# Feed-forward start: a peak over the partitions by two TensorE transposes, and a stage end that no longer waits for its last stores

## The chip, the cores and the metric

The kernel runs on one core of a Trainium2 chip. The core has five engines that run their own instruction streams and meet at semaphores: TensorE (PE; its weight loads are listed as PEld), VectorE (DVE), ScalarE (ACT), GpSimd (POOL) and SyncE (SP), whose queue issues nearly all DMAs here. The metric is the time of one execution on the device in microseconds; lower is better. Of a kernel that is run several times the median is given.

## What is computed

A decoder block on x of 16 batches by 224 positions by 512 channels, each part behind a layer norm: self-attention, cross-attention over 16 by 750 context rows, and a feed-forward part with quantised activations and weights. The change lies at the start of the feed-forward part, whose input is rounded to 16 bits with one scale for the whole tensor:

```python
def act_qdq(x):
    qmax = 2.0 ** (ACT_BITS - 1) - 1.0
    scale = jnp.maximum(jnp.max(jnp.abs(x)) / qmax, 1e-12)
    return jnp.clip(jnp.round(x / scale), -qmax - 1.0, qmax) * scale
...
x = act_qdq(x)
up = act_qdq(x @ lpbq_dequant(w_up).T)
gate = act_qdq(x @ lpbq_dequant(w_gate).T)
...
x = x + _L0_xattn_ref(ctx_1024, _layernorm(x, axis=-1), ...)
x = x + _L0_ffn_ref(_layernorm(x, axis=-1), ...)
```

The scale needs the largest magnitude of all of the normed x before a single element can be rounded. The weights are rounded to 4 bits with one scale for each block of 32 (`lpbq_dequant`), and are turned (transposed) on the chip.

## The kernel before

`build` calls four stages one after the other: `self_attention`, `query_projection`, `cross_attention`, `feed_forward`. Each stage is one or more blocks. In a block every engine has its own hand-written program, and at the end of a block all engines meet (the rows of line 996 are the end of cross-attention's block). A stage that took its semaphores from `semaphores` adds a second small block, in which SP clears them (line 64), with another meeting of all engines.

**Cross-attention** runs batch by batch. For each batch it makes the residual sum (`xout`, stored to the DRAM tensor x2 by `store`, line 1200) and its layer norm (`normal`, stored to xn by `store_normal`, line 1204). DVE keeps the running peak of |normal| for each partition in the SBUF tile `peak_x` (line 1578), which the feed-forward part reads. After the last batch SP waits until all stores of x2 and xn have landed (lines 1240 and 1241), and only then comes to the end of the block.

**Feed-forward, first block** (`gate_then_up`). The 28 tiles of x (128 rows each) are loaded from xn (`load_x`, line 2037), turned by PE into a PSUM bank (`turn_x`, line 1824), rounded by DVE to 16-bit integers (`quantise_x`, line 1927, which needs the scale r_x), and split into a high half by ACT (`high`, line 1867) and a low half by DVE (`low`, line 1935). A weight tile is loaded (`load_w`, line 2042), DVE takes its block scales (`scales`, lines 1940 to 1942), POOL divides by them (`divide`, line 2023), ACT rounds (`round_steps`, line 1871), DVE multiplies back (`values`, line 1947), PE turns it (`turn_w`, line 1832), ACT and DVE split it (lines 1877 and 1953). A product (`product`, lines 75 to 77) is twelve matmuls: 168 of them, n = 0 to 167, first all gate products, then all up products. The first one needs four finished x tiles and one finished weight tile.

The order on each engine is written out by one loop over n from -5 to the end, so a step that waits holds up everything behind it on its engine. The start of it, as far as the prediction uses it:

- SP: load weights 0 and 1, x tiles 0 to 3, weights 2 and 3; then x tiles 4 and 5, each as soon as a tile has been turned.
- PE: turn x tiles 0 and 1, then (n = -3) tile 2, (n = -2) weight 0 and tile 3, (n = -1) weight 1, then product 0.
- POOL: wait for `x_peak`, reduce `s.peak` over the partitions with `partition_all_reduce` into `s.whole` (line 2027), then `divide(0)`, `divide(1)` and so on; after the last weight one more such reduction for the gate's peak (line 2031).
- DVE: reduce `peak_x` to one number for each partition (line 1981), `scales(0)`, then wait for `x_whole` and work out the scale (`unit_scale`, lines 1695 to 1699), `quantise_x(0)`; n = -4: `scales(1)`, `low(0)`, `quantise_x(1)`; n = -3: `values(0)`, `scales(2)`, `low(1)`, `quantise_x(2)`; and so on.
- ACT: n = -4: `round_steps(0)`, `high(0)`; n = -3: `round_steps(1)`, `high(1)`; and so on.

**The later blocks**, `product_peaks` and `down_product`, each begin with a `partition_all_reduce` as well (lines 2158 and 2279). `down_product` reads x2 for the last residual sum.

Of the kernel before, what the change touches and what calls it, by code (L numbers as in the profile page):

```python
# [39 lines left out]
def wait(eng, sem, value):  # L40

    if isinstance(value, int) and value <= 0:
        return
    eng.wait_ge(sem, value)
# [932 lines left out]
KVW = KVH * XD  # L977


def cross_attention(nc, ident, ctx_t, qn, x1, wkv_t, wo_t, norm_w, x2, xn, peak_x, NB=BATCH):  # L980

# [12 lines left out]
    with semaphores(nc) as new_semaphore, ExitStack() as ctx:  # L996
# [6 lines left out]
        def sem(name):  # L1003
            return new_semaphore("b_" + name)
# [41 lines left out]
        piece_bank = [ctx.enter_context(nc.psum_tensor(f"b_piece{i}", [P, 512], F32)) for i in range(2)]  # L1046

        w_in = sem("w_in")
        res_in, x2_out = sem("res_in"), sem("x2_out")
        c_in = [sem(f"c_in{i}") for i in range(2)]  # L1050
        q_in = [sem(f"q_in{i}") for i in range(4)]
        c_high, c_low = sem("c_high"), sem("c_low")
# [12 lines left out]
            sem("recip_done"), sem("attn_done"), sem("attn_high"), sem("attn_low"))  # L1065
        wo_done, wo_read = sem("wo_done"), sem("wo_read")
        n_var_done, n_root_done, n_refined = sem("n_var_done"), sem("n_root_done"), sem("n_refined")
        n_done, n_peaked, n_out = sem("n_done"), sem("n_peaked"), sem("n_out")
        own_dve, own_act = sem("own_dve"), sem("own_act")

        U = 8
# [109 lines left out]
        @block.sync  # L1181
        def _(sp):
            def load_ctx(b, n):
                wait(sp, c_low, at(b, CT, n - 1))
                sp.dma_start(craw[n % 2][:, :, :], ctx_t[b, n]).then_inc(c_in[n % 2], 16)

            def load_q(b, n):

                wait(sp, qt_done, at(b, 8, n - 3))
                for twice in range(2):  # L1190
                    for h in range(2):
                        sp.dma_start(q2[n % 4][:, :, h, twice, :], q_v[b, :, :, 2 * n + h, :]).then_inc(q_in[n % 4], 16)

            def load_residual(b):
                wait(sp, wo_read, at(b - 1, 4, 2))
                sp.dma_start(xres[:, :, :], x1_v[b]).then_inc(res_in, 16)

            def store(b):
                sp.wait_ge(wo_read, at(b, 4, 4))
                sp.dma_start(x2_v[b], xout[:, :, :]).then_inc(x2_out, 16)  # L1200

            def store_normal(b):
                sp.wait_ge(n_done, at(b, 1, 1))
                sp.dma_start(xn_v[b], normal[:, :, :]).then_inc(n_out, 16)

            def slot(b, u, front, back):
                if u == 3 and back:
                    store(b - 1)
                if u == 4 and back:
                    store_normal(b - 1)  # L1210
                if u == 3:
                    load_residual(b)
                if front:
                    for n in CTX_LOADS.get(u, ()):
                        load_ctx(b + 1, n)
                for ahead, n in Q_LOADS.get(u, ()):
                    if ahead == 0:
                        load_q(b, n)
                    elif front:
                        load_q(b + 1, n)  # L1220

            def front0():
                for half in range(2):
                    for i, w in enumerate(norm_w):
                        sp.dma_start(weights[half * XD:(half + 1) * XD, i:i + 1], w.rearrange("(d o) -> d o", o=1)).then_inc(w_in, 16)
                for n in range(2):
                    load_ctx(0, n)
                for n in range(4):
                    load_q(0, n)
                for n in range(2, CT):  # L1230
                    load_ctx(0, n)
                for n in range(4, 7):
                    load_q(0, n)

            def last():
                store(NB - 1)
                store_normal(NB - 1)

            steps(sp, front0, slot, last)
            sp.wait_ge(x2_out, 16 * NB)  # L1240
            sp.wait_ge(n_out, 16 * NB)

        @block.tensor
        def _(pe):
# [429 lines left out]
class Scalars:  # L1674


    def __init__(self, ctx, nc):
        def sb(name, n=1):
            return ctx.enter_context(nc.sbuf_tensor("s_" + name, [P, n], F32))

        self.peak_g, self.peak_u = sb("peak_g", NU), sb("peak_u", NU)
        self.peak_p, self.peak_o = sb("peak_p", NPAIR), sb("peak_o", NPAIR)
        self.peak, self.whole, self.unit, self.inv = sb("peak", 2), sb("whole", 2), sb("unit"), sb("inv")
        self.s_x, self.r_x = sb("s_x"), sb("r_x")
        self.s_g, self.r_g = sb("s_g"), sb("r_g")
        self.s_u, self.r_u = sb("s_u"), sb("r_u")
        self.s_p, self.r_p = sb("s_p"), sb("r_p")
        self.s_o, self.r_o = sb("s_o"), sb("r_o")
# [26 lines left out]
        return [self.place(f"{name}_{h}", offset + i * size, shape, F32R) for i, h in enumerate(("high", "low"))]  # L1715


def gate_then_up(nc, arena, ident, sem, xn, peak_x, w_gate, w_up, w_down, wg, wu, wd_dram, held, s, g_dram, u_dram, p_dram):

    NS = 2 * NU  # L1720
    XS, GRING, PRING, WRING, BRING = 4, 3, 3, 4, 2
# [37 lines left out]
    w_scaled, w_divided, w_rounded, w_valued = sem("g_w_scaled"), sem("g_w_divided"), sem("g_w_rounded"), sem("g_w_valued")  # L1759
    w_turned, w_high, w_low = sem("g_w_turned"), sem("g_w_high"), sem("g_w_low")  # L1760
    prod_done, copied, peaked = sem("g_prod"), sem("g_copied"), sem("g_peaked")
    x_peak, x_whole, g_peak, g_whole, scaled_g = sem("g_x_peak"), sem("g_x_whole"), sem("g_g_peak"), sem("g_g_whole"), sem("g_scaled")
    gq_dve, gq_act, sig_done, steps_done, p_done, p_peaked = (
        sem("g_gq_dve"), sem("g_gq_act"), sem("g_sig"), sem("g_steps"), sem("g_p"), sem("g_p_peaked"))
    own_dve = sem("g_own_dve")
# [46 lines left out]
    with ExitStack() as ctx:  # L1812
# [6 lines left out]
        def _(pe):  # L1819
# [15 lines left out]
            def product(n):  # L1835
# [11 lines left out]
                                     k == 0, k == KD - 1)  # L1847
                m.then_inc(prod_done, 1)

            for t in range(2):  # L1850
                turn_x(t)
            for n in range(-AHEAD, NS):
# [69 lines left out]
        def _(dve):  # L1922
# [56 lines left out]
                                  apply_absolute_value=True).then_inc(p_peaked, 1)  # L1979

            dve.tensor_reduce(s.peak[:, 0:1], peak_x[:, :], AX.X, ALU.max).then_inc(x_peak, 1)
            for n in range(-AHEAD, LAST):
                for w in weights_at(n, 4):
                    low_weight(w)
# [4 lines left out]
                if n < NS:  # L1989
                    t = tile_at(n, 2)  # L1990
                    if t is not None:
                        low(t)
                    if n >= 0:
                        peak(n)
                    if n == -AHEAD:
                        dve.wait_ge(x_whole, 1)
                        unit_scale(own, dve, s, 0, (None, 1.0), s.s_x, s.r_x)
                    t = tile_at(n, 1)
                    if t is not None and t < TILES:
                        quantise_x(t)  # L2000
# [17 lines left out]
        @block.gpsimd  # L2018
        def _(pool):
            def divide(w):  # L2020
                r = w % WRING
                pool.wait_ge(w_scaled, w + 1)
                pool.tensor_tensor(raw[r][:, :, :], raw[r][:, :, :], inv[r][:, :, None].broadcast_to([P, NB_BLOCK, WBLOCK]),
                                   ALU.mult).then_inc(w_divided, 1)

            pool.wait_ge(x_peak, 1)
            pool.partition_all_reduce(s.whole[:, 0:1], s.peak[:, 0:1], P, MAXIMUM).then_inc(x_whole, 1)
            for w in range(NW):
                divide(w)
            pool.wait_ge(g_peak, 1)  # L2030
            pool.partition_all_reduce(s.whole[:, 0:1], s.peak[:, 0:1], P, MAXIMUM).then_inc(g_whole, 1)

        @block.sync
        def _(sp):
            def load_x(t):
                wait(sp, x_turned, t - XS + 1)
                sp.dma_start(xs[t % XS][:, :], xn_v[t]).then_inc(x_in[t % XS], 16)

            def load_w(w):
# [176 lines left out]
                product_and_peak(m)  # L2216


def down_product(nc, arena, sem, keep, wd, wd_in, s, u_dram, p_dram, x2, out):

    LRING, QRING = 4, 2
    x2_v = x2.rearrange("b s d -> (b s) d").rearrange("(t p) d -> t p d", p=P)
# [20 lines left out]
    with ExitStack() as ctx:  # L2243
# [4 lines left out]
        def _(sp):  # L2248
# [4 lines left out]
            def load(i):  # L2253
# [4 lines left out]
                wait(sp, uq_done, i - LRING + 1)  # L2258
                sp.dma_start(u[slot][:, :], u_dram[c, f]).then_inc(u_in[slot], 16)

            for t in range(3):
                load_x(t)
            for i in range(LRING):
# [99 lines left out]
                add(t)  # L2363


def feed_forward(nc, ident, x2, w_gate, w_up, w_down, xn, peak_x, wd_dram, g_dram, u_dram, p_dram, out):

    with ExitStack() as ctx:
        s = Scalars(ctx, nc)
# [6 lines left out]
        wd = [arena.place(f"wd_{h}", at_ * KB, [P, FT, D], F32R) for h, at_ in (("high", 48), ("low", 24))]  # L2376
        keep = [arena.place(f"keep_{nm}", (96 + 12 * i) * KB, [P, FT * CHUNK], I16) for i, nm in enumerate("pu")]
        with semaphores(nc) as sem:
            gate_then_up(nc, arena, ident, sem, xn, peak_x, w_gate, w_up, w_down, wg, wu, wd_dram, held, s, g_dram, u_dram, p_dram)
        with semaphores(nc) as sem:  # L2380
            wd_in = sem("wd_in")
            product_peaks(nc, arena, sem, held, keep, wd, wd_dram, wd_in, s, u_dram, p_dram)
            down_product(nc, arena, sem, keep, wd, wd_in, s, u_dram, p_dram, x2, out)


def build(nc, t):
# [7 lines left out]
                              for n in ("gate", "up", "gated")]  # L2394
    with nc.sbuf_tensor("ident", [P, P], F32) as ident, nc.sbuf_tensor("peak_x", [P, NQ], F32) as peak_x, semaphores(nc) as lasting:
        q_out = [lasting(f"q_out{i}") for i in range(2)]
        eye = ident[:, :]
        self_attention(nc, eye, t["x"], t["wqkv_t"], t["self_wo_t"], t["theta_base"], t["log_xi"], t["pi_gate"], t["e_gate"], x1)
        query_projection(nc, eye, x1, t["wq_t"], qn, q_out)
        cross_attention(nc, eye, t["ctx_t"], qn, x1, t["wkv_t"], t["cross_wo_t"], (t["q_norm_w"], t["k_norm_w"]), x2, xn, peak_x[:, :])  # L2400
        feed_forward(nc, eye, x2, t["w_gate"], t["w_up"], t["w_down"], xn, peak_x[:, :], wd, g_dram, u_dram, p_dram, t["out"])


# [31 lines left out]
```

## Time and profile before

| | us |
|---|---|
| median of three runs | 3553.93 (3552.66 to 3557.46) |
| the profiled execution, its own time | 3556.92 |
| its span, first to last instruction | 3555.2 |
| cross-attention's last store issued (SP, line 1204) | at 2655.98 |
| first instruction of the feed-forward part (SP, line 2042) | at 2659.93 |
| first product of the feed-forward part (PE, line 75) | at 2687.94 |

All times inside the execution are counted from the first instruction. PE is busy 89% of the span, DVE 68%, ACT 55%, POOL 37%. The profile page has the whole execution; the timeline lists instructions in the order of time with the idle time of the engine ahead of each in brackets and what ended it; the view of a line lists all its instructions, sequencer instructions too, which do not count as busy.

### The profile page before, as it was taken

How to read it: one execution, taken by the hardware profiler on the slowest of the kernel's cores; microseconds unless marked ns; L12 is line 12 of the kernel's file. 1: busy time of each engine (PE TensorE's matmuls, PEld its weight loads, DVE VectorE, ACT ScalarE, POOL GpSimd, SP SyncE). 2: the span in 40 equal slices, each digit the busy share in tenths (PEclk: the TensorE clock that was granted, in tenths of full speed). 3: DMA queues.
4: the chain of work that ended last, by engine and by line, in shares of the span. 5: the costliest groups of instructions: out<-in, count | busy, mean ns of one | idle time of the engine just before them, and what ended most of it. 6: DMA issues, size and time to landing. Idle time of an engine off the chain costs nothing. (4 is left out here: it accounts for less than half of the span.)

```text
span 3555.2 us, 57869 instructions
## 1 busy us (share of the span) xinstructions
PE 3155.0 (89%) x17440; PEld 2310.9 (65%) x17440; DVE 2411.4 (68%) x4449; ACT 1938.0 (55%) x4484; POOL 1310.6 (37%) x1170
## 2 busy tenths in 40 slices
PE   6999999879589999999999999999978999980699
PEld 4777777657456666666666666666646887770587
DVE  7888888657456667666666766666756656776753
ACT  4777777635345555445555545555533335767763
POOL 3333333323345555555555555555532110000000
PEclk9999999989789999999999999999988999995899
DMA  1111111123311121111111112111014456879674
GB/s 64 38 37 32 31 31 31 32 98 131 112 46 49 37 53 44 44 48 49 51 36 49 46 42 50 48 51 38 23 44 136 141 176 204 278 267 374 229 258 150
DMA packets 285235, 328.74 MB, mean 92 GB/s; under 512 B 137648, under 2 KB 162224, under 8 KB 284336
## 3 DMA queue, kind: packets, MB, share of 16 engines
q1 hardware_dynamic: 280208, 306.24, 28.1%
q0 software_dynamic: 4896, 20.97, 1.5%
q8 instruction: 55, 0.90, 0.1%
q14 instruction: 76, 0.62, 0.1%
HBM read 213.88 MB, written 113.25 MB: 92 GB/s over the span
## 5 line engine op out<-in xcount | busy, mean ns | idle before, releaser
L1636 POOL TENSOR_TENSOR b_summed<-b_summed,b_expo 125x448 f32<-125x448 f32 x512 | 615.6, 1202 | 351.4 <-ACT b_expo L1412 327.3
L1516 DVE TENSOR_REDUCE b_neg_max<-b_max 112x1 fp32r<-112x750 f32 x512 | 480.7, 939 | 384.1 <-PE b_max L1303 380.4
L1412 ACT ACTIVATE b_expo<-b_score 125x448 f32<-125x448 f32 x768 | 405.5, 542 | 505.6 <-PE b_score L1323 494.2
L1337 PE MATMUL b_pv<-b_expo,b_v 125*64 125x224 f32 x3072 | 346.9, 361 | 0.0
L1303 PE MATMUL b_max<-b_k_split,b_q_twice 128*112 128x512 f32 (+1 forms) x1024 | 299.3, 374 | 42.3 <-DVE b_neg_max L1516 40.8
L1323 PE MATMUL b_score<-b_q_twice,b_k_split 128*125 128x448 f32 x768 | 298.6, 389 | 35.5 <-ACT b_expo L1412 35.1
L711 POOL TENSOR_TENSOR a_prob<-a_prob,a_inv_total 112x448 f32<-112x448 f32 (+1 forms) x128 | 164.8, 1309 | 348.2 <-DVE a_inv_total L637 348.2
L1323 PE MATMUL b_score<-b_q_max,b_k_max 128*125 128x448 f32 x768 | 281.0, 366 | 0.0
L1337 PEld LDWEIGHTS b_pv<-b_expo,b_v 125*64 125x64 f32 x3072 | 197.9, 136 | 114.4 <-issue 61.2
L1303 PEld LDWEIGHTS b_max<-b_k_split,b_q_twice 128*112 128x112 f32 x1024 | 146.4, 176 | 182.5 <-DVE b_neg_max L1516 112.8
L75 PE MATMUL d_prod<-f_wd_high,f_d_ot_high 128*128 128x512 f32 x336 | 132.8, 395 | 126.0 <-DVE f_d_ot_low L2336 126.0
L498 ACT ACTIVATE a_prob<-a_prob,a_neg_max 112x112 f32<-112x112 f32 (+1 forms) x512 | 214.7, 422 | 3.1 <-DVE a_inv_total L637 1.7
L1323 PEld LDWEIGHTS b_score<-b_q_twice,b_k_split 128*125 128x125 f32 x768 | 143.3, 187 | 80.7 <-ACT b_expo L1412 51.9
L75 PE MATMUL b_piece<-b_wkv_high,b_cpair_high 128*125 128x512 f32 x384 | 154.5, 402 | 40.7 <-POOL b_cpair_low L1617 38.3
L1636 POOL TENSOR_TENSOR b_summed<-b_expo 125x448 f32<-125x448 f32 x128 | 146.1, 1141 | 106.8 <-ACT b_expo L1412 106.7
L1884 ACT ACTIVATE f_g_out<-g_prod 128x512 f32<-128x512 f32 x156 | 92.8, 595 | 165.0 <-PE g_prod L77 164.2
L1383 ACT ACTIVATE b_kv<-b_piece 125x512 f32<-125x512 f32 x96 | 57.4, 598 | 223.5 <-PE b_piece L77 223.5
L75 PE MATMUL a_shared<-a_wqkv_high,a_xnt_high 128*112 128x512 f32 x384 | 159.6, 416 | 15.3 <-DVE a_wqkv_low L646 8.7
L1623 POOL TENSOR_TENSOR b_square<-b_kv 125x256 f32<-125x256 f32 x96 | 59.0, 615 | 268.6 <-ACT b_kv L1383 154.3
L75 PEld LDWEIGHTS d_prod<-f_wd_high,f_d_ot_high 128*128 128x128 f32 x336 | 63.4, 189 | 143.7 <-issue 123.0
L77 PE MATMUL a_shared<-a_wqkv_low,a_xnt_high 128*112 128x512 f32 x384 | 153.2, 399 | 0.0
L76 PE MATMUL a_shared<-a_wqkv_high,a_xnt_low 128*112 128x512 f32 x384 | 152.4, 397 | 0.0
(304 smaller groups left out, 8494.1 us busy)
## 6 DMA issues: line engine op xcount, KB each, us to landing
b_q<-qn SPq DMA_DIRECT2D x512, 56.0 KB, 2.0
b_craw<-in_ctx_t_dram SPq DMA_DIRECT2D x96, 250.0 KB, 2.7
gate<-f_g_out SPq DMA_DIRECT2D x84, 256.0 KB, 2.1
f_g_in<-gate SPq DMA_DIRECT2D x42, 512.0 KB, 3.9
up<-f_g_out SPq DMA_DIRECT2D x72, 256.0 KB, 2.3
f_o_u<-up SPq DMA_DIRECT2D x36, 512.0 KB, 8.7
f_d_p<-gated SPq DMA_DIRECT2D x72, 256.0 KB, 4.3
f_d_u<-up SPq DMA_DIRECT2D x72, 256.0 KB, 4.5
```

Source lines behind the costliest of these rows:

```text
L75: pe.matmul(out, sh, mh, start=start, stop=False)
L76: pe.matmul(out, sl, mh, start=False, stop=False)
L77: return pe.matmul(out, sh, ml, start=False, stop=stop)
L498: act.activation(prob[g][:, h, c], prob[g][:, h, c], ACT.Exp, bias=neg_max[:, q, h:h + 1], scale=SCALE, accum_out=total[:, q, h:h + 1]).th ...
L711: pool.tensor_tensor(pr[:, :, c0:c1], pr[:, :, c0:c1], inv_total[:, q, :, None].broadcast_to([TQ, GH, c1 - c0]), ALU.mult).then_inc(prob_d ...
L1303: m = pe.matmul(max_bank[0:TQ, c0:c1], q_twice[:, h, q * TQ:(q + 1) * TQ], k_split[:, j, c0:c1], start=True, stop=True)
L1323: m = pe.matmul(bank, keys[:, j, cols], queries[:, 2 * u:2 * u + 2, :].rearrange("p h t -> p (h t)"), start=i == 0, stop=i == 1)
L1337: m = pe.matmul(pv_bank[u % 2][h * XD:(h + 1) * XD, 0:SEQ], v[:, t, j, :], expo[place(u, t)][:, h * SEQ:(h + 1) * SEQ], start=t == 0, stop ...
L1412: act.activation(expo[place(u, t)][:, :], score_bank[t % 2][0:CW, 0:2 * SEQ], ACT.Exp).then_inc(exp_done, 1)
L1516: dve.tensor_reduce(neg_max[:, s:s + 1], max_bank[0:TQ, 0:CTX], AX.X, ALU.max, negate=True).then_inc(max_done, 1)
L1636: pool.tensor_tensor(summed[u % 2][:, :], first_[:, :], second[:, :], ALU.add).then_inc(summed_done, 1)
L1884: act.activation(out_of(n), prod_bank[n % 4][:, :], ACT.Copy).then_inc(copied, 1)
```

## The change

Two things change. First, the peak over the partitions at the start of the feed-forward part is no longer made by POOL. PE turns the 128 by 1 column of peaks into a row in PSUM, DVE takes the maximum of that row and writes it 128 times into a new one-partition row `s.row`, PE turns this row into a column, and DVE copies the column to `s.whole`; the scale is then worked out at once, ahead of `scales(0)`, where it stood behind it. Second, cross-attention's SP no longer waits for the last stores of x2 and xn; the two semaphores now belong to `build`, and the waits move to the readers: to the x tiles of the last batch (tiles 26 and 27) in `load_x`, and to the start of `down_product` for x2.

```diff
 def cross_attention(...):
...
             steps(sp, front0, slot, last)
-            sp.wait_ge(x2_out, 16 * NB)
-            sp.wait_ge(n_out, 16 * NB)
...
 class Scalars:
+        self.row = ctx.enter_context(nc.sbuf_tensor("s_row", [1, P], F32))
...
 def gate_then_up(...):
         @block.tensor
+            pe.wait_ge(x_peak, 1)
+            pe.transpose(w_bank[0][0:1, 0:P], s.peak[:, 0:1], ident).then_inc(x_row_in, 1)
+            pe.wait_ge(x_row, 1)
+            pe.transpose(w_bank[1][:, 0:1], s.row[:, :], ident[0:1, 0:1]).then_inc(x_whole, 1)
             for t in range(2):
                 turn_x(t)
...
         @block.vector
             dve.tensor_reduce(s.peak[:, 0:1], peak_x[:, :], AX.X, ALU.max).then_inc(x_peak, 1)
+            dve.wait_ge(x_row_in, 1)
+            own.done(dve.tensor_reduce(s.whole[0:1, 0:1], w_bank[0][0:1, 0:P], AX.X, ALU.max))
+            dve.tensor_copy(s.row[:, :], s.whole[0:1, 0:1].broadcast_to([1, P])).then_inc(x_row, 1)
+            dve.wait_ge(x_whole, 1)
+            own.done(dve.tensor_copy(s.whole[:, 0:1], w_bank[1][:, 0:1]))
+            unit_scale(own, dve, s, 0, (None, 1.0), s.s_x, s.r_x)
             for n in range(-AHEAD, LAST):
...
-                    if n == -AHEAD:
-                        dve.wait_ge(x_whole, 1)
-                        unit_scale(own, dve, s, 0, (None, 1.0), s.s_x, s.r_x)
...
         @block.gpsimd
-            pool.wait_ge(x_peak, 1)
-            pool.partition_all_reduce(s.whole[:, 0:1], s.peak[:, 0:1], P, MAXIMUM).then_inc(x_whole, 1)
             for w in range(NW):
                 divide(w)
...
         @block.sync
             def load_x(t):
                 wait(sp, x_turned, t - XS + 1)
+                if (t + 1) * P > (BATCH - 1) * SEQ:
+                    sp.wait_ge(n_out, 16 * BATCH)
                 sp.dma_start(xs[t % XS][:, :], xn_v[t]).then_inc(x_in[t % XS], 16)
...
 def down_product(...):
+            sp.wait_ge(x2_out, 16 * BATCH)
             for t in range(3):
                 load_x(t)
```

## Rows read from the trace of the kernel before

**Rows 1.** The page: span, PE busy in 40 slices (tenths), end chain by engine.

```profile
span 3555.2 us, 57869 instructions
...
PE   6999999879589999999999999999978999980699
...
PE 6%; DVE 1%; issue 0%; ACT 0%; POOLq 0%
```

**Rows 2.** Timeline, 2655.9 to 2662.8: start us, length us, engine, line, operation, [idle before].

```profile
2655.98 0.32 SPq L1204 DMA_DIRECT2D xn<-b_normal  x1
...
2659.93 0.83 SPq L2042 DMA_DIRECT2D f_g_raw<-in_w_gate_dram  x2
2659.99 0.15 DVE L1981 TENSOR_REDUCE s_peak<-peak_x 128x1 f32<-128x2 f32 x1 [2.59 <-PEq L64]
2660.81 1.85 SPq L2037 DMA_DIRECT2D f_g_xs<-xn  x4
...
2662.71 0.69 DVE L1940 TENSOR_REDUCE f_g_scale<-f_g_raw 128x16 f32<-128x512 f32 x1 [2.57 <-DMA f_g_raw<-in_w_gate_dram]
```

**Rows 3.** Waits of SP, 2640 to 2700: waiter, awaited, total us, times, longest.

```profile
SPq L1241 <- DMA xn<-b_normal: 2.8, 1, 2.8
```

**Rows 4.** Line 996: operation, count, ns min/median/max, first and last start.

```profile
L996 DVEq DRAIN  x1: 199/199/199, 2657.3 to 2657.3; - x1
```

**Rows 5.** Timeline, 2665 to 2688.

```profile
2665.16 0.72 PEld L1824 LDWEIGHTS g_turn<-ident,f_g_xs 128*128 128x128 f32 x4 [15.66 <-DMA f_g_xs<-xn]
...
2666.31 1.43 SPq L2037 DMA_DIRECT2D f_g_xs<-xn  x2
2667.95 0.38 POOL L2027 PARTITION_ALL_REDUCE s_whole<-s_peak  x1 [30.98 <-issue]
2668.39 0.06 DVE L1695 MEMSET s_unit<- 128x1 f32 x1 [4.50 <-POOL s_whole L2027]
...
2669.37 0.75 DVE L1927 TENSOR_SCALAR f_g_xq<-g_turn,s_r_x 128x512 int16<-128x512 f32 x1
...
2670.96 0.25 DVE L1942 RECIPROCAL f_g_inv<-f_g_scale 128x16 f32<-128x16 f32 x1
2675.47 2.05 POOL L2023 TENSOR_TENSOR f_g_raw<-f_g_raw,f_g_inv 128x512 f32<-128x512 f32 x2 [7.14 <-issue]
2676.54 0.63 ACT L1871 ACTIVATE f_g_steps<-f_g_raw 128x512 int16<-128x512 f32 x1 [20.59 <-POOL f_g_raw L2023]
2677.08 0.61 ACT L1867 ACTIVATE f_g_xt_high<-f_g_xq 128x512 fp32r<-128x512 int16 x1
...
2677.72 0.69 DVE L1935 TENSOR_TENSOR f_g_xt_low<-f_g_xq,f_g_xt_high 128x512 fp32r<-128x512 int16 x1 [6.51 <-ACT f_g_xt_high L1867]
...
2687.94 0.80 PE L75 MATMUL g_prod<-f_g_xt_high,f_wg_high 128*128 128x512 f32 x1 [4.01 <-DVE f_g_xt_low L1935]
```

**Rows 6.** Lines 2027, 2023, 2031 and 729: POOL's sequencer instructions, and one idle time.

```profile
L2027 POOLq MODIFY_POOL_CONFIG  x2: 11/14/16, 2660.2 to 2660.2; - x2
...
L2023 POOLq MODIFY_POOL_CONFIG  x2: 83/83/83, 2668.3 to 2668.3; - x2
...
L2031 POOLq MODIFY_POOL_CONFIG  x2: 11/11/11, 2936.8 to 2936.8; - x2
...
L729 POOLq MODIFY_POOL_CONFIG  x2: 11/11/11, 1.3 to 1.3; - x2
...
  issue: 8.4, 1
```

**Rows 7.** Timeline of DVE, 2951 to 2952.

```profile
2951.71 0.24 DVE L2003 TENSOR_REDUCE s_peak<-s_peak_g 128x1 f32<-128x84 f32 x1
```

**Rows 8.** A small matmul of cross-attention, by its tile.

```profile
L1310 PE MATMUL b_piece<-b_eye,b_neg_max x128: 361/367/536, 1006.1 to 2624.0; 112*4 112x448 f32 x128
```

**Rows 9.** Windows: us, busy us (count) of PE, PEld, DVE, ACT, POOL, granted PE clock, DMA.

```profile
2640.60:2646.60 6.00, 5.46 (x12) 3.48 (x12) 0.49 (x1) 0.00 (x0) 0.00 (x0) 0.54 0.00 0
...
2687.90:2693.80 5.90, 5.86 (x15) 4.59 (x16) 2.46 (x5) 0.96 (x2) 1.94 (x2) 0.50 0.01 3
...
2694.00:2720.00 26.00, 26.00 (x137) 21.70 (x135) 23.59 (x47) 13.93 (x26) 6.95 (x6) 1.00 0.61 176
...
2900.00:2950.00 50.00, 49.75 (x234) 40.83 (x233) 27.44 (x48) 18.79 (x34) 4.77 (x5) 1.00 0.50 159
```

More of the change, by code:

```diff
@@ L977, with cross_attention @@
 KVW = KVH * XD
-def cross_attention(nc, ident, ctx_t, qn, x1, wkv_t, wo_t, norm_w, x2, xn, peak_x, NB=BATCH):
+def cross_attention(nc, ident, ctx_t, qn, x1, wkv_t, wo_t, norm_w, x2, xn, peak_x, x2_out, n_out, NB=BATCH):
     q_v = qn.rearrange("b (q p) (h d) -> b p q h d", p=TQ, d=XD)
@@ L1048, in cross_attention @@
         w_in = sem("w_in")
-        res_in, x2_out = sem("res_in"), sem("x2_out")
+        res_in = sem("res_in")
         c_in = [sem(f"c_in{i}") for i in range(2)]
@@ L1067, in cross_attention @@
         n_var_done, n_root_done, n_refined = sem("n_var_done"), sem("n_root_done"), sem("n_refined")
-        n_done, n_peaked, n_out = sem("n_done"), sem("n_peaked"), sem("n_out")
+        n_done, n_peaked = sem("n_done"), sem("n_peaked")
         own_dve, own_act = sem("own_dve"), sem("own_act")
@@ L1715, in pair, with gate_then_up @@
         return [self.place(f"{name}_{h}", offset + i * size, shape, F32R) for i, h in enumerate(("high", "low"))]
-def gate_then_up(nc, arena, ident, sem, xn, peak_x, w_gate, w_up, w_down, wg, wu, wd_dram, held, s, g_dram, u_dram, p_dram):
+def gate_then_up(nc, arena, ident, sem, xn, n_out, peak_x, w_gate, w_up, w_down, wg, wu, wd_dram, held, s, g_dram, u_dram, p_dram):
     NS = 2 * NU
@@ L1761, in gate_then_up @@
     prod_done, copied, peaked = sem("g_prod"), sem("g_copied"), sem("g_peaked")
-    x_peak, x_whole, g_peak, g_whole, scaled_g = sem("g_x_peak"), sem("g_x_whole"), sem("g_g_peak"), sem("g_g_whole"), sem("g_scaled")
+    x_peak, x_row_in, x_row, x_whole, g_peak, g_whole, scaled_g = sem("g_x_peak"), sem("g_x_row_in"), sem("g_x_row"), sem("g_x_whole"), sem("g_g_peak"), sem("g_g_whole"), sem("g_scaled")
     gq_dve, gq_act, sig_done, steps_done, p_done, p_peaked = (
@@ L2216, in _, with down_product @@
                 product_and_peak(m)
-def down_product(nc, arena, sem, keep, wd, wd_in, s, u_dram, p_dram, x2, out):
+def down_product(nc, arena, sem, keep, wd, wd_in, s, u_dram, p_dram, x2, x2_out, out):
     LRING, QRING = 4, 2
@@ L2363, in _, with feed_forward @@
                 add(t)
-def feed_forward(nc, ident, x2, w_gate, w_up, w_down, xn, peak_x, wd_dram, g_dram, u_dram, p_dram, out):
+def feed_forward(nc, ident, x2, x2_out, w_gate, w_up, w_down, xn, n_out, peak_x, wd_dram, g_dram, u_dram, p_dram, out):
     with ExitStack() as ctx:
@@ L2378, in feed_forward @@
         with semaphores(nc) as sem:
-            gate_then_up(nc, arena, ident, sem, xn, peak_x, w_gate, w_up, w_down, wg, wu, wd_dram, held, s, g_dram, u_dram, p_dram)
+            gate_then_up(nc, arena, ident, sem, xn, n_out, peak_x, w_gate, w_up, w_down, wg, wu, wd_dram, held, s, g_dram, u_dram, p_dram)
         with semaphores(nc) as sem:
@@ L2382, in feed_forward @@
             product_peaks(nc, arena, sem, held, keep, wd, wd_dram, wd_in, s, u_dram, p_dram)
-            down_product(nc, arena, sem, keep, wd, wd_in, s, u_dram, p_dram, x2, out)
+            down_product(nc, arena, sem, keep, wd, wd_in, s, u_dram, p_dram, x2, x2_out, out)
 def build(nc, t):
@@ L2396, in build @@
         q_out = [lasting(f"q_out{i}") for i in range(2)]
+        x2_out, n_out = lasting("x2_out"), lasting("n_out")
         eye = ident[:, :]
@@ L2399, in build @@
         query_projection(nc, eye, x1, t["wq_t"], qn, q_out)
-        cross_attention(nc, eye, t["ctx_t"], qn, x1, t["wkv_t"], t["cross_wo_t"], (t["q_norm_w"], t["k_norm_w"]), x2, xn, peak_x[:, :])
-        feed_forward(nc, eye, x2, t["w_gate"], t["w_up"], t["w_down"], xn, peak_x[:, :], wd, g_dram, u_dram, p_dram, t["out"])
+        cross_attention(nc, eye, t["ctx_t"], qn, x1, t["wkv_t"], t["cross_wo_t"], (t["q_norm_w"], t["k_norm_w"]), x2, xn, peak_x[:, :], x2_out, n_out)
+        feed_forward(nc, eye, x2, x2_out, t["w_gate"], t["w_up"], t["w_down"], xn, n_out, peak_x[:, :], wd, g_dram, u_dram, p_dram, t["out"])
 def kernel(**inputs):
```

## The prediction, made before the changed kernel ran

> **What bounds the kernel now.** I read the page first, then the timeline at the seam between cross-attention and the feed-forward part, then the views of single lines, which show sequencer instructions too. In the page the reader sees PE at 9 tenths in most slices and a dip where the two stages meet, slices 30 and 31 of 40 [rows 1]. The end chain accounts for about 7% of the span only [rows 1]; it says nothing of this seam, so the seam has to be followed.
>
> Followed back from the first product at 2687.94, the seam is one chain of waits. DVE, back to back from `low(0)` at 2677.72 on, delivers the four x tiles and the first weight, and PE waits for its last `low` [rows 5]. `low(0)` itself ended an idle time of 6.51 us and was released by ACT's `high(0)` at 2677.08. ACT had stood 20.59 us at `round_steps(0)`, which stands ahead of it and waits for POOL's `divide(0)` at 2675.47 [rows 5]. So POOL sets the time here, though the divide takes a microsecond.
>
> Why was POOL late? Its reduction ran at 2667.95 for 0.38 us, and the first divide 7.14 us behind its end, both behind idle time marked "issue", which is no wait that the profile knows [rows 5]. The view of the lines fills it in: a MODIFY_POOL_CONFIG pair belongs to line 2027 at 2660.2, 7.75 us ahead of the reduction, and another to line 2023 at 2668.3, 7.17 us ahead of the divide [rows 6]. The same instruction at the kernel's start, line 729 at 1.3, is followed by 8.4 us of "issue" [rows 6]. I read this as POOL changing to another set of operations and back, 7 to 8 us each way. The reduction of 0.38 us thus costs POOL about 15 us, and its divide was ready at 2663.9 or so, when DVE had the first block scales (1.2 us from 2662.71 [rows 2]).
>
> Ahead of that stands the seam itself. SP's wait at line 1241 took 2.8 us, from the end of the store's issue at 2656.3 to 2659.1 [rows 2, 3], while DVE, the last engine to finish its work, drained from 2657.3 for 0.2 us, to 2657.5 [rows 4]. First feed-forward issue: 2659.93, 0.8 us behind SP's release [rows 2].
>
> **The seam's wait (removed).** The last to arrive is now DVE at 2657.5 in place of SP at 2659.1 (my reading is 2659.15). The 0.8 us of the two meetings stay. SP's first load moves from 2659.93 to about 2658.3, DVE's first reduction from 2659.99 to 2658.35: 1.65 us earlier. All eight first loads move with it, as they stand in SP's order unchanged: weight 0, seen by DVE at 2662.71 [rows 2], at 2661.05; x tile 0, seen by PE at 2665.16 [rows 5], at 2663.5. The new waits cost nothing: a store lands some 3 us behind its issue, and tiles 26 and 27 are the last of 28 to be loaded, `down_product` later still. Without that cover SP would hold up every load and store queued behind the wait for what is left of those 3 us.
>
> **The peak by PE and DVE (added).** On the path of DVE: its reduction 0.15 [rows 2], a transpose, a reduction of a row, a copy, a transpose, a copy, and `unit_scale`, which takes 0.98 from 2668.39 to 2669.37 [rows 5]. No row shows so small a transpose; the nearest is the matmul of line 1310, 0.36 to 0.54 us [rows 8]. Small DVE operations take 0.06 to 0.25 [rows 5]. A hand-over between engines took 0.06 (POOL's end at 2668.33 to DVE's 2668.39 [rows 5]). Low end: 0.15 + 2 x 0.36 + 3 x 0.06 + 0.98 = 2.0. High end: 0.15 + 2 x 0.54 + 3 x 0.25 + 0.98 + 5 x 0.06 = 3.3. I take 3.2, since PE comes from idle. The scale is then ready at 2661.55, half a microsecond behind weight 0; `scales(0)`, queued behind it, runs to 2662.8. Queued behind PE's two transposes are the turns of x, but tile 0 lands only at 2663.5. So the addition costs nothing: its cover is the landing of x tile 0, and it is gone once the peak takes more than about 5.1 us (2664.6 for the turned tile, less 1.2 for `scales(0)`, less 2658.35).
>
> **POOL's reduction (removed), and what is late next.** POOL last ran the same kind of operation (tensor-tensor) in cross-attention, so its divide follows `scales(0)` at once: 2662.8 to 2663.9, rounding on ACT to 2664.5. Next is x tile 0: it lands at 2663.5; SP's follow-up load shows it turned at 2666.25 before, 1.1 us behind its landing [rows 5], so 2664.6 now. `quantise_x(0)` starts at 2664.65. From its start to the end of `scales(1)` DVE took 1.84 us (2669.37 to 2671.21 [rows 5]), so DVE is free at 2666.5, and `high(0)` (0.61 [rows 5]) is done on ACT by 2666.1. `low(0)` starts at 2666.5, where it was 2677.72: **11.2 us earlier**. From there to the first product DVE stood back to back for 10.2 us; the second divide, the last thing of that stretch that was done beforehand in the old run, now falls at 2666.5 to 2667.9, and its rounding and `high(1)` end at 2669.0, before DVE wants it (2669.4). First product: about 2676.7.
>
> **Does the shift reach the end?** PE is busy 26.00 of 26 us from 2694 on and 49.75 of 50 at 2900 [rows 9], so nothing there catches up, and the later blocks start from events of this one. The second reduction, line 2031, keeps its change of operations: MODIFY_POOL_CONFIG at 2936.8, peak to be reduced at 2951.95 [rows 6, 7]. 15 us of cover for a change of 7 to 8.4: hidden, as now.
>
> **The clock.** From 2687.9 to 2693.8 PE ran at 0.50, the 1.2 GHz level, and at 1.00 (2.4 GHz) from 2694; at 2640.6 it was the same for 6 us behind a short idle time [rows 9]. The work ahead of the first product keeps its distances, so I take no change. Bounds: all of it at the higher level would save half of 5.9, 2.9 us; a rise one microsecond later costs 0.5.
>
> **Sum.** Against the profiled run: 3556.92 (span 3555.2 and 1.7 around it) less 11.2 is 3545.7. That run lies 3.0 above the median of 3553.93, so the forecast against the median is 3542.7.
>
> **The rivals.**
> (a) POOL still pays one change ahead of its first divide, at the head of the block. 2658.5 + 7.2 to 7.75 gives 2666.0; divide, rounding and `high(0)` to 2668.3; `low(0)` at 2668.4: 9.3 earlier, 3544.6. For it: line 2023 has such a pair. Against: it stands behind another operation set.
> (b) The 15 us are no property of the reduction but of POOL's start in this block. Then divide(0) moves by the 1.65 us alone, and the time is 3552.3, within the bound. Against: the pairs carry the lines of the two operations, and the second comes 0.05 us behind the reduction's end [rows 5, 6].
> The Trainium skill, GPSIMD Engine Reference, section 4.1 (Engine selection), speaks for keeping POOL: it names GPSIMD for a reduction along partitions. By that rule alone (0.38 us of work against 3.2 us) the swap loses, and what is left is the seam, case (b). The trace weighs against it with 7.75 and 7.17 us around those 0.38. Section 2.1 (Instruction dispatch) of that page puts a freshly loaded kernel's code load at approximately 6 µs; the trace agrees in kind, with more.
> (c) Slower: the peak's path of five hand-overs between PE and DVE is itself the stall. It is free up to 5.1 us, takes back what the rest brings at 5.1 + 11.2 = 16.3 us, 3.3 us a hand-over, and at 4.5 us each (22.5 us and 3.2 of work, 9.4 over that point) the time is 3553.93 + 9.4 = 3563.3. Against: hand-overs of 0.06.
> (d) The shift is partly given back, by a later wait that I didn't see: half of it gives 3548.3.
>
> **How the numbers follow.** Forecast 0.82; (a) 0.05; (b) 0.05; (c) 0.03; (d) 0.05. About 0.2% (7 us) is what a measurement of this kernel can tell from no change. Forecast and (a) lie beyond it (11.2 and 9.3), though medians move by some 2 us, so 0.02 of them goes to no difference: faster 0.85, within 0.2% 0.12 with (b) and (d), slower 0.03. Range: from 3542.7 down by the clock's 2.9 and 2 of scatter to 3538, up by (a)'s 1.9 and as much scatter, to 3547.
>
> **What would show it.** No MODIFY_POOL_CONFIG ahead of line 2023 and the first divide at 2664 or earlier; SP's first load near 2658.3; the scale ready by 2662; first `low` near 2666.5, first product near 2676.7; the pair of line 2031 still there and hidden. It would be wrong if POOL's first divide still stood behind "issue", if the peak took over 5 us, or if x tile 0 landed later than 2664.

## The result, and the profile after

| | before | after |
|---|---|---|
| median of 7 runs, us | 3553.93 (3551.94 to 3557.46) | 3541.57 (3539.36 to 3546.40) |
| ratio to before, 95% interval | | 0.9965 (0.9955 to 0.9975) |
| span of the profiled execution, us | 3555.2 | 3539.9 |

The kernel became 0.35% faster, 12.4 us (8.9 to 16.0 by the interval). The spans differ by 15.3 us, more than the medians; 2.2 us of that lie ahead of the place where the change begins. A better measure of the seam lies inside one profile: the distance from the end of DVE's last work in cross-attention (its update of `peak_x`) to what follows. These are the rows of it before that were not shown yet, from the timeline:

```profile
2657.24 0.16 DVE L1578 TENSOR_TENSOR peak_x<-peak_x,b_n_peak 112x2 f32<-112x2 f32 x1
...
2697.55 0.47 PE L75 MATMUL g_prod<-f_g_xt_high,f_wg_high 128*128 128x512 f32 x1
```

and this is the seam of the changed kernel, same view (lines 1850 and 1852 are the new transposes, 1984 to 1989 DVE's part of the peak, 1694 to 1698 the scale; answers to [rows 2, 5]):

```profile
2653.81 0.32 SPq L1204 DMA_DIRECT2D xn<-b_normal  x1
...
2655.07 0.16 DVE L1576 TENSOR_TENSOR peak_x<-peak_x,b_n_peak 112x2 f32<-112x2 f32 x1
2655.88 0.83 SPq L2048 DMA_DIRECT2D f_g_raw<-in_w_gate_dram  x2
2655.94 0.15 DVE L1984 TENSOR_REDUCE s_peak<-peak_x 128x1 f32<-128x2 f32 x1 [0.71 <-PEq L64]
...
2656.15 0.37 PE L1850 MATMUL g_wturn<-ident,s_peak 128*1 128x128 f32 x1 [8.35 <-DVE s_peak L1984]
2656.56 0.28 DVE L1986 TENSOR_REDUCE s_whole<-g_wturn 1x1 f32<-1x128 f32 x1 [0.47 <-PE g_wturn L1850]
...
2656.88 0.21 DVE L1987 COPY s_row<-s_whole 1x128 f32<-1x128 f32 x1
...
2657.15 0.26 PE L1852 MATMUL g_wturn<-ident,s_row 1*128 1x1 f32 x1 [0.62 <-DVE s_row L1987]
2657.45 0.16 DVE L1989 COPY s_whole<-g_wturn 128x1 f32<-128x1 f32 x1 [0.36 <-PE g_wturn L1852]
...
2658.40 0.21 DVE L1698 TENSOR_SCALAR s_r_x<-s_inv,s_unit 128x1 f32<-128x1 f32 x1
2658.80 0.69 DVE L1943 TENSOR_REDUCE f_g_scale<-f_g_raw 128x16 f32<-128x512 f32 x1 [0.18 <-DMA f_g_raw<-in_w_gate_dram]
...
2660.06 1.05 POOL L2029 TENSOR_TENSOR f_g_raw<-f_g_raw,f_g_inv 128x512 f32<-128x512 f32 x1 [25.26 <-DVE f_g_inv L1945]
...
2660.63 3.14 PE L1823 MATMUL g_turn<-ident,f_g_xs 128*128 128x128 f32 x12 [3.22 <-DMA f_g_xs<-xn]
...
2661.78 0.75 DVE L1930 TENSOR_SCALAR f_g_xq<-g_turn,s_r_x 128x512 int16<-128x512 f32 x1 [1.81 <-PE g_turn L1823]
...
2663.54 0.63 DVE L1938 TENSOR_TENSOR f_g_xt_low<-f_g_xq,f_g_xt_high 128x512 fp32r<-128x512 int16 x1
...
2673.88 0.79 PE L75 MATMUL g_prod<-f_g_xt_high,f_wg_high 128*128 128x512 f32 x1 [4.01 <-DVE f_g_xt_low L1938]
...
2682.78 0.47 PE L75 MATMUL g_prod<-f_g_xt_high,f_wg_high 128*128 128x512 f32 x1
```

The reader is to see three things. POOL's first divide has "DVE" in its brackets, not "issue": it follows the block scales at once. The view of its line names no other cause ahead of any of the 36 divides, and no MODIFY_POOL_CONFIG:

```profile
L2029 POOL TENSOR_TENSOR f_g_raw<-f_g_raw,f_g_inv x36: 1047/1049/1369, 2660.1 to 2920.8; 128x512 f32<-128x512 f32 x36
...
  DVE f_g_inv L1945: 247.4, 36
```

DVE's `quantise_x(0)` (line 1930) now waits for PE's turn of x tile 0, and that for a DMA. And from DVE's last work the first load is 0.65 us away (2.53 before), the first product 18.65 (30.54), the third product, where PE has reached its steady pace, 27.55 (40.15). So 12.6 us were won by the third product, and 13.1 by the end of the span, 884.7 against 897.8 us away. The way from the third product to the end is less steady: it took 857.1 to 859.6 us in the 14 profiles of this document, with no order by kernel. In two more profiles of the changed kernel 12.7 and 10.6 us are left at the end. So no large part was given back; a loss of 1 or 2 us would not show.

The one pair of MODIFY_POOL_CONFIG that the first block of the feed-forward part still has is that of the gate's peak, as before 15 us ahead of its use (the view of line 2035, answer to [rows 6]):

```profile
L2035 POOLq MODIFY_POOL_CONFIG  x2: 11/14/16, 2922.0 to 2922.1; - x2
L2035 POOL PARTITION_ALL_REDUCE s_whole<-s_peak x1: 380/380/380, 2937.3 to 2937.3; - x1
```

### The profile page after: what moved, and what is told of

It is laid out like the page before. It is cut to its first block and busy times, and to the rows that moved or that the text cites. A ratio compares the mean times of both kernels' runs of the same rounds, so it can differ in the third digit from the quotient of the medians.

```text
span 3539.9 us, 57871 instructions
## 1 busy us (share of the span) xinstructions
PE 3152.7 (89%) x17442; PEld 2309.4 (65%) x17442; DVE 2410.7 (68%) x4452; ACT 1937.1 (55%) x4484; POOL 1308.3 (37%) x1169
## 5 line engine op out<-in xcount | busy, mean ns | idle before, releaser
L75 PE MATMUL a_shared<-a_wqkv_high,a_xnt_high 128*112 128x512 f32 x384 | 159.2, 414 | 15.3 <-DVE a_wqkv_low L646 9.3
L76 PE MATMUL b_piece<-b_wkv_high,b_cpair_low 128*125 128x512 f32 x384 | 152.2, 396 | 0.0
```

What stands on the lines that cost most here:

```text
L75: pe.matmul(out, sh, mh, start=start, stop=False)
L76: pe.matmul(out, sl, mh, start=False, stop=False)
```

## The experiments

Distances are from the end of DVE's last work in cross-attention, in the profile of each run. No kernel leaves out or changes a part of the computation; some do work whose result nobody reads. Each ratio is to the kernel before as it ran beside that kernel on the same chip, where its median lay between 3553.93 and 3557.92 us; medians of different rows are not to be compared.

| kernel | median us | ratio to before (95%) | x tile 0 on PE | first product | third product |
|---|---|---|---|---|---|
| before | 3553.93 | | 7.77 | 30.54 | 40.15 |
| after, first | 3541.57 | 0.9965 (0.9955 to 0.9975) | 5.40 | 18.65 | 27.55 |
| after, again | 3543.06 | 0.9966 (0.9954 to 0.9978) | 5.39 | 18.64 | 27.39 |
| after, third | 3543.68 | 0.9963 (0.9949 to 0.9976) | 6.68 | 19.92 | 28.10 |
| e1 seam only | 3553.71 | 0.9993 (0.9984 to 1.0002) | 5.62 | 29.09 | 37.95 |
| e2 peak only | 3545.03 | 0.9969 (0.9959 to 0.9980) | 7.44 | 20.69 | 29.53 |
| e3 idle reduction | 3553.95 | 0.9999 (0.9990 to 1.0008) | 5.45 | 27.78 | 37.39 |
| e7 early change | 3547.04 | 0.9976 (0.9967 to 0.9985) | 5.58 | 21.68 | 30.43 |
| e4 trip twice | 3550.23 (one run) | | 5.31 | 19.50 | 27.79 |
| e4 trip six times | 3551.38 | 0.9987 (0.9978 to 0.9996) | 9.94 | 25.40 | 34.39 |
| e5 x first | 3543.67 | 0.9966 (0.9952 to 0.9979) | 3.42 | 18.73 | 27.19 |
| e8 ACT rounds | 3542.69 | 0.9965 (0.9953 to 0.9977) | 5.73 | 17.48 | 26.84 |
| e9 and fillers | 3540.70 | 0.9956 (0.9942 to 0.9969) | 5.49 | 17.24 | 25.68 |
| e10 more fillers | 3543.41 | 0.9955 (0.9941 to 0.9968) | 5.44 | 17.20 | 24.04 |

**The two halves (e1, e2).** e1 takes the change back in PE, DVE and POOL; e2 takes it back in cross-attention:

```diff
# e1_seam_only
-            pe.wait_ge(x_peak, 1)
-            pe.transpose(w_bank[0][0:1, 0:P], s.peak[:, 0:1], ident).then_inc(x_row_in, 1)
...
+            pool.wait_ge(x_peak, 1)
+            pool.partition_all_reduce(s.whole[:, 0:1], s.peak[:, 0:1], P, MAXIMUM).then_inc(x_whole, 1)
             for w in range(NW):
                 divide(w)
# e2_peak_only
             steps(sp, front0, slot, last)
+            sp.wait_ge(x2_out, 16 * NB)
+            sp.wait_ge(n_out, 16 * NB)
```

> The changed kernel once more, beside its two halves on the same chip. Measured from the end of cross-attention's last work (DVE's line that updates peak_x): first load 0.65 us behind it, first product 18.7 us behind it, as in its first profile (before: 2.5 and 30.5). Time about 12 us under the kernel before.

> Only the second half of the change: the waits for the last stores go to the readers, POOL makes the peak as before. Theory (POOL's two changes of operations bound the seam): the first load comes 0.65 us behind DVE's last work in place of 2.5, the whole chain through POOL moves with it, first product 28.6 us behind DVE's last work; time 1.9 us under the kernel before, 3552, which the interval can't tell from it. Rival (the wait for the stores was the larger part): most of the 12 us, 3543.

> Only the first half: the peak by PE and DVE, SP waits for the last stores as before. Theory: no MODIFY_POOL_CONFIG before the first divide, first load 2.5 us behind DVE's last work, x tile 0 sets the time, first product 20.5 us behind DVE's last work (18.7 + 1.9); time 10 us under the kernel before, 3544. Rival (seam): 3552.

To the third product, e1 wins 2.2 us, e2 10.6; together 12.8, the whole change 12.6 (12.8 and 12.0 in its other two profiles). By time e1 can't be told from the kernel before, e2 can. So the two halves add up within that scatter, and some five sixths lie in the peak. At the first product e1 wins 1.45 us, not 1.9: from POOL's first pair to its divide it took 15.7 us there (2657.9 to 2673.59) and 15.3 before. The rival that the stores were the larger part falls.

**What in the reduction is dear (e3, e7).** e3 leaves the changed kernel as it is and lets POOL make a reduction that nobody uses. e7 goes the other way: POOL keeps the true reduction, as in e1, but a needless one at the end of cross-attention takes the first change of operations into POOL's idle time:

```diff
# e3_idle_reduce, on the changed kernel
+            pool.wait_ge(x_peak, 1)
+            pool.partition_all_reduce(s.whole[:, 1:2], s.peak[:, 0:1], P, MAXIMUM).then_inc(x_spare, 1)
             for w in range(NW):
                 divide(w)
# e7_early_switch, on e1, end of cross-attention's POOL program
+                pool.memset(early[:, 0:1], 0.0).then_inc(early_set, 1)
+                pool.wait_ge(early_set, 1)
+                pool.partition_all_reduce(early[:, 1:2], early[:, 0:1], P, MAXIMUM).then_inc(early_done, 1)
```

> The changed kernel with POOL's reduction put back ahead of its divides, into a scalar that nobody reads and nobody waits for. Theory (a change of operations each way, 7.8 and 7.2 us, which only the divides behind it feel): MODIFY_POOL_CONFIG pairs at both lines, first divide 15.5 us behind the line that makes s.peak (2671.4 where it was 2660.1), first low half and first product some 10 us later than in the changed kernel, time 3551.7. Rival 1 (only the first change is dear): first divide 8 us behind, product 3 us later, 3544. Rival 2 (POOL's reduction was late because something waited for its result): no loss, 3541.6.

> POOL keeps the reduction as in the kernel with the seam alone, and makes one more of the same kind, on a tile of zeros that nobody reads, at the end of its program in cross-attention, where it has nothing to do for 20 us. Theory (each change of operations is paid where POOL meets it): the first change now lies in that idle time, the true reduction has no pair ahead of it and runs 1.1 us behind DVE's last work, the divide's pair and 7.0 to 7.8 us stand behind it, first divide at 8.9 us, low(0) at 11.3, first product at 21.7 us in place of 29.1; time 3544.6. Rival 1 (a block's first reduction always pays): 29. Rival 2 (only the change to the reduction costs): 18.7, 3541.6.

Of e3 (line 2034 is the idle reduction, line 2030 the divide), first the views of the two lines, then POOL's timeline:

```profile
L2034 POOLq MODIFY_POOL_CONFIG  x2: 11/14/16, 2656.2 to 2656.2; - x2
...
L2030 POOLq MODIFY_POOL_CONFIG  x2: 83/83/83, 2663.6 to 2663.6; - x2
```

```profile
2663.25 0.38 POOL L2034 PARTITION_ALL_REDUCE s_whole<-s_peak  x1 [28.40 <-issue]
2670.58 2.05 POOL L2030 TENSOR_TENSOR f_g_raw<-f_g_raw,f_g_inv 128x512 f32<-128x512 f32 x2 [6.96 <-issue]
```

The same of e7 (line 1655 is the early reduction, 2034 the true one, 2030 the divide):

```profile
L1655 POOLq MODIFY_POOL_CONFIG  x2: 11/14/16, 2636.8 to 2636.9; - x2
...
L2030 POOLq MODIFY_POOL_CONFIG  x2: 83/83/83, 2657.4 to 2657.5; - x2
```

```profile
2642.84 0.38 POOL L1655 PARTITION_ALL_REDUCE b_early<-b_early  x1 [6.19 <-issue]
2657.13 0.35 POOL L2034 PARTITION_ALL_REDUCE s_whole<-s_peak  x1 [13.92 <-DVE s_peak L1988]
2665.38 2.05 POOL L2030 TENSOR_TENSOR f_g_raw<-f_g_raw,f_g_inv 128x512 f32<-128x512 f32 x2 [7.89 <-DVE f_g_inv L1949]
```

In e3 the scale is on time and nobody waits for POOL's result, and still the first product is 9.1 us later than in the changed kernel (expected 10; the two changes took 7.0 us each, at the short end). By time it can't be told from the kernel before (0.9999); in the distances 2.8 us are left at the first product, where e1, with the seam alone, has 1.45. In e7 the true reduction has no pair of its own and runs 0.97 us behind DVE's last work; what is left is the change back. Its first product, 21.68 us, is the expected 21.7. Read the divide's brackets in e7 with care: they name DVE, whose block scales were ready some 4 us earlier; the pair at 2657.45, 7.9 us ahead, tells the cause. So the reduction is cheap and each change of operations is dear, 6.0 to 7.9 us in these runs, and it is paid by whatever POOL does next. What POOL does in that time no run shows.

**The cover of the peak (e4).** The round trip through PE and DVE, twice and six times over:

```diff
+            for i in range(2):                      # 6 in the other kernel
+                dve.wait_ge(x_row_in, i + 1)
...
+                own.done(dve.tensor_copy(s.whole[:, 0:1], w_bank[1][:, 0:1]))
+                dve.sem_inc(x_again, 1)
             unit_scale(own, dve, s, 0, (None, 1.0), s.s_x, s.r_x)
```

> The changed kernel with the round trip of the peak (transpose, reduction, copy, transpose, copy) made twice over, on the same data. One trip takes 1.5 us in the changed kernel. Theory (cover of the peak: the landing of x tile 0, some 2 us of idle time on DVE ahead of quantise_x(0)): the scale is ready 1.5 us later and the block scales with it, low(0) moves by 0.2 us at most, first product 18.7 to 18.9 us behind DVE's last work of cross-attention. Rival (c) (the peak's path sets the time): 20.2 us.

> The same with the round trip made six times over: 7.5 us more. Theory: the cover of 2 us is used up and the rest is paid once; scale ready at 11 us behind DVE's last work, first divide 1.3 us behind that, low(0) 6.1 us later than in the changed kernel, first product at 24.7 us; time 6 us above the changed kernel, 3548. Rival (c): all 7.5. Rival (the peak is hidden at any length, the chain through POOL sets the time): no change, 3541.6.

A trip takes 1.56 us. One more cost 0.85 in the first product, not the 0.2 at most that I expected; five more (7.8 us) cost 6.75, expected 6. So there is a cover, of 0.7 us (1.56 less 0.85) to 1.05 (7.8 less 6.75), less than I had reckoned. The timelines of the two show why (line 2035 is the divide, 1942 the low half):

```profile
2669.55 1.05 POOL L2035 TENSOR_TENSOR f_g_raw<-f_g_raw,f_g_inv 128x512 f32<-128x512 f32 x1 [0.99 <-DVE f_g_inv L1949]
...
2669.78 1.37 DVE L1942 TENSOR_TENSOR f_g_xt_low<-f_g_xq,f_g_xt_high 128x512 fp32r<-128x512 int16 x1 [0.31 <-ACT f_g_xt_high L1874]
```

```profile
2672.11 1.05 POOL L2035 TENSOR_TENSOR f_g_raw<-f_g_raw,f_g_inv 128x512 f32<-128x512 f32 x1 [0.61 <-DVE f_g_inv L1949]
...
2672.71 1.00 DVE L1942 TENSOR_TENSOR f_g_xt_low<-f_g_xq,f_g_xt_high 128x512 fp32r<-128x512 int16 x1 [0.68 <-ACT f_g_xt_high L1874]
```

With the trip made twice, `quantise_x(0)` is not late: it still waits for x tile 0. But `low(0)` waits for ACT first (0.31 us: the later divide makes ACT's rounding late, and `high(0)` stands behind it), and then it takes 1.37 us in place of 0.63, beside POOL's second divide. Less the 0.21 by which `values(0)`, now clear of POOL, is shorter (0.67 in place of 0.88), that makes the 0.85. It ends at 2671.15, 0.55 us behind the end of that divide (2670.60); with six trips at 2673.71, again 0.55 behind its divide's 2673.16.

**What binds next (after, third; e5).** The third profile of the changed kernel is a test that came by itself: its x tile 0 reached PE 1.28 us later than in the first, and its first product came 1.27 later.

```profile
2664.99 3.14 PE L1823 MATMUL g_turn<-ident,f_g_xs 128*128 128x128 f32 x12 [4.50 <-DMA f_g_xs<-xn]
...
2678.23 0.79 PE L75 MATMUL g_prod<-f_g_xt_high,f_wg_high 128*128 128x512 f32 x1 [4.01 <-DVE f_g_xt_low L1938]
```

> The changed kernel, as the measure for the two versions beside it: first product 18.7 us behind DVE's last work of cross-attention, time 12 us under the kernel before.

e5 loads x tile 0 first:

```diff
-            for w in range(2):
-                load_w(w)
-            for t in range(CTILES):
+            load_x(0)
+            load_w(0)
+            load_x(1)
+            load_w(1)
+            for t in range(2, CTILES):
                 load_x(t)
```

> The changed kernel with SP's first loads in another order: x tile 0, weight 0, x tile 1, weight 1, then as before. Theory (x tile 0 now sets the time, as third load): it is turned at 4.6 us behind DVE's last work in place of 6.5; the block scales of weight 0 end at 5.4, quantise_x(0) starts then, 1.1 us earlier; first product at 17.6 us in place of 18.7; time 1 us lower, 3540.5, which the interval can't tell. Rival (the order doesn't matter, as the eight loads share the DMA engines): 18.7.

x tile 0 came 2 us earlier and `quantise_x(0)` 1.1 us earlier, as expected, but the first product didn't move (18.73). `scales(1)` now waits for weight 1, `low(0)` for ACT, and then `low(0)` falls beside POOL's divide and takes 1.36:

```profile
2663.21 0.69 DVE L1943 TENSOR_REDUCE f_g_scale<-f_g_raw 128x16 f32<-128x512 f32 x1 [0.26 <-DMA f_g_raw<-in_w_gate_dram]
...
2664.47 1.05 POOL L2029 TENSOR_TENSOR f_g_raw<-f_g_raw,f_g_inv 128x512 f32<-128x512 f32 x1 [0.97 <-DVE f_g_inv L1945]
...
2664.71 1.36 DVE L1938 TENSOR_TENSOR f_g_xt_low<-f_g_xq,f_g_xt_high 128x512 fp32r<-128x512 int16 x1 [0.32 <-ACT f_g_xt_high L1870]
```

**A further version (e8 to e10).** From the rounding of x tile 0 to the first product DVE is back to back, 12.1 us, of which 10.3 from `low(0)` on. e8 gives the rounding of the first four x tiles to ACT. e9 adds transposes of the identity on PE in its gaps ahead of weight 0 (6), weight 1 (4) and product 0 (12); e10 makes the 12 to 30:

```diff
# e8_act_rounds, ACT's program (DVE keeps the later tiles)
+            def quantise_x(t):
+                act.wait_ge(x_turned, t + 1)
+                act.activation(xq[:, t, :, :], ..., ACT.Copy, scale=s.r_x[:, 0:1]).then_inc(x_quantised, 1)
...
# e9_act_rounds_fill, PE's program
+                for i in range({-2: 6, -1: 4, 0: 12}.get(n, 0)):
+                    pe.transpose(prod_bank[3][:, 0:P], ident, ident)
```

> A version built on the changed kernel: the first four x tiles are rounded to 16 bits by ACT, which has idle time there, in place of DVE. Theory (behind the landing of x tile 0, DVE is back to back for 10.3 us and sets the first product): four rounding steps of 0.67 leave DVE, three of them out of that stretch, low(0) starts some 0.7 us earlier as well; first product at 15.9 us in place of 18.7, time 2.7 us under the changed kernel, less than the interval can tell. Rival (ACT or x tiles 1 to 3 take over as the limit): 18 or more.

> The same with 22 transposes of the identity on PE, whose result nobody reads, in its gaps ahead of weight 0, weight 1 and product 0. In the changed kernel PE runs its first product at the 1.2 GHz level for 4.3 us. Theory: with PE at work in those gaps the higher level is granted from the first product on; up to 2 us less behind the first product. Rival: the level rises as late as before and the fillers only delay product 0, by up to 2 us.

> The version with fillers, 30 transposes ahead of product 0 in place of 12. In the run with 12 the granted clock was 1.00 from 2668.2 on, the fillers ended 2.75 us ahead of product 0, and the clock fell to 0.50 from 2674.9 to 2678.2, inside the first product. Theory (the gap made it fall): fillers at 0.12 us each end half a microsecond ahead of product 0, the clock stays at 1.00, the first product takes 3 us in place of 4.5. Rival (it would have fallen anyway, or the fillers meet the lower level and run 0.27 us each): first product late by up to 4 us, or as slow as before. Time: 1.5 us less or 4 more, around 3540.

e8 wins 1.2 us in the first product, not 2.7: `low(0)` is no earlier, since DVE now waits 2.2 us for ACT's rounding and high half, and DVE's `values(1)`, beside a divide, takes 1.53. In e9 the windows show the granted clock up, then down again inside the first product (2674.18 on):

```profile
2668.20:2672.00 3.80, 2.60 (x22) 2.12 (x20) 3.64 (x7) 2.24 (x5) 2.02 (x2) 1.00 0.66 191
2674.10:2674.90 0.80, 0.72 (x3) 0.63 (x4) 0.80 (x3) 0.00 (x0) 0.80 (x1) 1.00 0.00 0
2674.90:2676.00 1.10, 1.10 (x5) 0.83 (x4) 1.10 (x2) 0.63 (x1) 0.13 (x1) 0.51 0.00 0
```

The fillers had ended 2.75 us ahead of the product. In e10, with 30 of them, 0.80 us was left, and the clock stays at 2.4 GHz (product 0 from 2676.09):

```profile
2670.00:2676.00 6.00, 3.93 (x34) 3.69 (x34) 5.76 (x12) 3.85 (x7) 2.56 (x3) 1.00 0.63 173
2676.00:2680.00 4.00, 3.91 (x19) 3.27 (x20) 2.72 (x7) 1.48 (x3) 1.99 (x2) 1.00 0.00 0
```

The third product then comes 24.04 us behind DVE's last work, 3.5 earlier than in the changed kernel's first profile. At the end of the span only 1.2 us of that are left (883.5 against 884.7), no more than its scatter there, and by time (0.9955 against 0.9963 to 0.9966) e10 can't be told from the changed kernel. Whether it is faster as a whole stays open.

## Why the prediction held, point by point

- **What bounds.** The chain through POOL, read from "issue" and the pairs of MODIFY_POOL_CONFIG, was the bound; e3 and e7 show it with the reduction put back and with one change hidden. Rivals (a) and (b) are out: the divide has no pair ahead of it in the changed kernel, and it stands 0.1 us behind its block scales.
- **The rule on partitions.** The reduction itself is quick here (0.35 to 0.38 us, 0.97 us behind DVE's last work in e7). Yet the route through PE and DVE wins, 2.67 us from 2655.94 to the scale at 2658.61, for the changes around the reduction. GPSIMD Engine Reference of the Trainium skill, section 4.1 (Engine selection), names GPSIMD for reductions along partitions. The runs decide against it in this place. Section 2.1 (Instruction dispatch) of that page of the Trainium skill puts the code load of a freshly loaded kernel at approximately 6 µs. The trace agrees in kind, with 6.0 (e7, early) to 7.9.
- **The seam.** 1.65 us predicted, 1.88 measured (2.53 less 0.65). I carried over 0.8 us for the two meetings of the engines; with DVE as the last to come they took 0.6. The new waits cost nothing, as predicted: SP's waits in the changed kernel's profile name neither of the two last stores.
- **The added path.** 3.2 us taken from bounds of 2.0 and 3.3; 2.67 measured. Between its ends, but the high value was the worse choice. Rival (c), with a path of 16 us and more, is out.
- **Its cover: the step that failed.** "Free up to 5.1 us" counted DVE and the landing of x tile 0 only. The scale also delays the block scales, these the divide, and that ACT's queue and DVE's `low`. e4 shows that at 4.2 us of path 0.85 is already paid, most of it because `low(0)` then falls beside POOL's second divide, a collision that the prediction did not reckon with. At the path that the change has, none of this shows: `quantise_x(0)` waits 1.81 us for x tile 0, and `low(0)` for nobody.
- **Size.** First product 11.2 us earlier predicted; 11.9, 11.9 and 10.6 in three profiles, the last with a late x tile 0. Third product 12.0 to 12.8. The 0.7 us more come with x tile 0, which reached PE 2.4 us earlier (7.77 less 5.40) where the prediction carried over 1.65. Of that, 0.2 is the seam's and 0.5 is luck: from the first load's issue to x tile 0 on PE it took 4.75, 4.75 and 6.03 us in the changed kernel's three profiles, and 5.24 before.
- **The clock: the step "I take no change" missed as well**, within its bounds. The low level lasted 5.9 us into the products before [rows 9], 4.4 in the changed kernel's window:

```profile
2673.80:2678.20 4.40, 4.32 (x10) 3.45 (x11) 2.49 (x6) 0.63 (x1) 1.97 (x2) 0.50 0.01 4
2678.20:2704.20 26.00, 26.00 (x137) 21.66 (x137) 22.17 (x45) 13.43 (x25) 6.94 (x6) 1.00 0.55 167
```

  That is worth the 0.7 us between 11.9 and 12.6. It is not the change's own: e1, with POOL's reduction, had 4.4 too, and e3 5.9. What sets its length stays open; from the first to the third product it took 9.61 us before and 8.90, 8.75 and 8.18 in the changed kernel's three profiles.
- **Rival (d)**, a shift partly given back, is out at the size that it had (half): 12.0 to 12.8 us at the third product, 10.6 to 13.1 at the end.

## What to carry to other kernels

Read "issue" ahead of a POOL operation together with its line's sequencer instructions: an operation of 0.4 us can cost 6 to 8 us before it and as much after, paid by whatever POOL does next. It can be moved to other engines, or the change can be put where POOL is idle; with only the way there hidden, e7 came within 3.0 us of the changed kernel at the first product. When a gain is a few tenths of a per cent, measure distances inside one profile from a fixed event just ahead of the change; the first product agreed within 1.3 us in three profiles of the changed kernel, where the interval of the time reaches some 3.6 us to either side. Close to the change is best: by the end of the span the profiles of one kernel differ by 2.5 us.

## What the runs showed that I had not expected

A DVE operation with both inputs in SBUF that begins beside a POOL tensor-tensor ends about 0.55 us behind the end of POOL's, however long it has been running by then: 1.37, 1.36 and 1.00 us in place of 0.63 for the same `low`. When `low` begins first, POOL's divide takes 1.36 in place of 1.05. An operation of the same shape with one input in PSUM is not slowed (the low half of a weight, line 1956, 0.68 us beside a divide and elsewhere):

```profile
2673.36 1.37 POOL L2029 TENSOR_TENSOR f_g_raw<-f_g_raw,f_g_inv 128x512 f32<-128x512 f32 x1 [2.12 <-DVE f_g_inv L1945]
2673.74 0.68 DVE L1956 TENSOR_TENSOR f_wg_low<-g_wturn,f_wg_high 128x512 fp32r<-128x512 f32 x1
...
2674.34 0.94 DVE L1950 TENSOR_TENSOR f_g_raw<-f_g_steps,f_g_scale 128x512 f32<-128x512 int16 x1
```

The last of these rows has both inputs in SBUF and ends at 2675.28, 0.55 us behind the divide. I read this as the two taking turns. GPSIMD Engine Reference of the Trainium skill, section 1 (Specifications), says that GpSimd's SBUF interfaces are shared with VectorE, with contention for DVE instructions that have two SBUF inputs. The trace agrees. So moving a step forward by half a microsecond can cost 0.7 (`low(0)` in e5).
